# Last two blocks of a fused attention and feed-forward kernel: copies and sums on ScalarE, the old sums through TensorE, and two branches placed ahead of them

## What was changed

For blocks 6 and 7 ScalarE, in place of VectorE, copies the flipped features and makes the sums. The old content of `y_sum` is brought into PSUM by a product with the identity matrix, and the projection accumulates onto it. The projections of blocks 5, 6 and 7 write to banks 0, 1 and 2. TensorE projects block 6 before it flips block 7; block 5's projection comes behind the products of group 13. TensorE and ScalarE read the flag and branch earlier: both of their bodies begin with the work of the last blocks, which thus stands in the program twice, and the short body lies behind the general one.

```diff
@@ -121,6 +121,8 @@
         return sub_bank(s)[:, P:2 * P]
 
     def project_area(s):
+        if s >= SUBS - 3:
+            return bank[:, s - (SUBS - 3), 0:P]
         return sub_bank(s)[:, 2 * P:3 * P]
 
     with nc.Block() as block:
@@ -147,7 +149,10 @@
 
 
             def store(first, end):
-                sp.wait_ge(sem["attention_added"], end)
+                if end > SUBS - 2:
+                    sp.wait_ge(sem["tail_added"], end - (SUBS - 2))
+                else:
+                    sp.wait_ge(sem["attention_added"], end)
                 sp.dma_start(io["out"][:, first * P:end * P], y_sum[:, first * P:end * P]).then_inc(sem["y_stored"], 16)
 
             sp.dma_start(x_nat[:, 0], x[0]).then_inc(sem["x_loaded0"], 16)
@@ -469,10 +474,6 @@
             flag = general["flagged"](dve)
             turn_outputs(SUBS - 2)
             turn_outputs(SUBS - 1)
-            features_out(SUBS - 2)
-            features_out(SUBS - 1)
-            add_attention(SUBS - 2)
-            add_attention(SUBS - 1)
             general["vector"](dve, flag, ahead)
 
 
@@ -539,6 +540,22 @@
                     act.wait_ge(sem["pv_done"], n - E_RING + 1)
                 nc.scalar.activation(probs[:, n % E_RING, half].rearrange("p g m -> p (g m)"), score_slot(2 * n + half).rearrange("p g n -> p (g n)"),
                                      ACT.Exp, bias=mem["shift"][:, 0:1], scale=SCORE_SCALE).then_inc(sem["exp_done"], 1)
+
+            def last_features(s):
+                act.wait_ge(sem["o_flipped"], s + 1)
+                act.wait_ge(sem["projected"], s - 1)
+                nc.scalar.activation(o_feat[:, 0, (s % 2) * P:(s % 2 + 1) * P], flip_area(s), ACT.Identity).then_inc(sem["tail_copied"], 1)
+
+
+            def last_sums(s):
+                act.wait_ge(sem["projected"], s + 1)
+                nc.scalar.activation(y_sum[:, s * P:(s + 1) * P], project_area(s), ACT.Identity, bias=mem["bias_u"]).then_inc(sem["tail_added"], 1)
+
+
+            def last_blocks():
+                for s in (SUBS - 2, SUBS - 1):
+                    last_features(s)
+                    last_sums(s)
 
             act.wait_ge(sem["ones_ready"], 1)
             load_table(ACT.Silu)
@@ -571,7 +588,7 @@
             for n in range(GROUPS):
                 for half in range(2):
                     exponents(n, half)
-            general["scalar"](act)
+            general["scalar"](act, last_blocks)
 
 
         @block.tensor
@@ -710,6 +727,8 @@
                     pe.wait_ge(sem["v_out"], s + 1)
                     if s < 2:
                         pe.wait_ge(sem["ff_added"], s + 1)
+                    elif s == SUBS - 1:
+                        pe.wait_ge(sem["o_copied"], s - 1)
                     else:
                         pe.wait_ge(sem["attention_added"], s - 1)
                 for c in range(CHUNKS):
@@ -728,9 +747,27 @@
 
             def project(s):
                 pe.wait_ge(sem["o_copied"], s + 1)
-                if s + 2 < SUBS:
+                if s == SUBS - 3:
+                    pe.wait_ge(sem["exp_done"], 2 * GROUPS - 2)
+                else:
                     pe.wait_ge(sem["v_out"], s + 3)
                 nc.tensor.matmul(project_area(s), mem["wu"], o_feat[:, 0, (s % 2) * P:(s % 2 + 1) * P], start=True, stop=True).then_inc(sem["projected"], 1)
+
+            def old_sums(s):
+                pe.wait_ge(sem["exp_done"], 2 * GROUPS)
+                pe.wait_ge(sem["ff_added"], TILES)
+                nc.tensor.matmul(project_area(s), mem["ident"], y_sum[:, s * P:(s + 1) * P], start=True, stop=False)
+
+
+            def project_onto_sums(s):
+                pe.wait_ge(sem["tail_copied"], s - (SUBS - 2) + 1)
+                nc.tensor.matmul(project_area(s), mem["wu"], o_feat[:, 0, (s % 2) * P:(s % 2 + 1) * P], start=False, stop=True).then_inc(sem["projected"], 1)
+
+
+            def last_blocks():
+                project_onto_sums(SUBS - 2)
+                flip_outputs(SUBS - 1)
+                project_onto_sums(SUBS - 1)
 
             pe.wait_ge(sem["zeros_set"], 1)
             warm_up(WARM_UPS, bank[:, 3])
@@ -768,25 +805,24 @@
             down(1)
             for n in range(2, GROUPS):
                 s, h = divmod(n, HALVES)
+                if n == GROUPS - 2:
+                    ahead = pe.mark_branch_hint_location()
                 pe.wait_ge(sem["exp_done"], 2 * n - 1)
                 scores(n, (0, 1))
-                if n == GROUPS - 1:
-                    project(SUBS - 3)
                 weighted_values(n - 2)
                 if h == 0 and s >= 2:
                     values(s)
                     flip_outputs(s - 2)
                 if h == 1 and 2 <= s < SUBS - 1:
                     project(s - 2)
-            ahead = pe.mark_branch_hint_location()
+            project(SUBS - 3)
             weighted_values(GROUPS - 2)
             weighted_values(GROUPS - 1)
+            flag = general["flagged"](pe)
             flip_outputs(SUBS - 2)
-            flag = general["flagged"](pe)
-            flip_outputs(SUBS - 1)
-            project(SUBS - 2)
-            project(SUBS - 1)
-            general["tensor"](pe, flag, ahead)
+            old_sums(SUBS - 2)
+            old_sums(SUBS - 1)
+            general["tensor"](pe, flag, ahead, last_blocks)
 
 
 
@@ -832,7 +868,7 @@
             pool.memset(values, 1.0).then_inc(s_("ones_set"), 1)
 
 
-    def tensor(pe, flag, ahead):
+    def tensor(pe, flag, ahead, last_blocks):
 
         def up(k, u, b):
             if k >= 1:
@@ -904,8 +940,9 @@
                 pe.wait_ge(s_("attention_added"), s)
             nc.tensor.matmul(ring[:, 3, 0:P], mem["wu"], o_feat, start=True, stop=True).then_inc(s_("projected"), 1)
 
-        pe.br_eq(flag, 0, on_true="tensor_end", on_false="tensor_general").branch_hint(ahead)
+        pe.br_eq(flag, 0, on_true="tensor_last", on_false="tensor_general").branch_hint(ahead)
         with nc.body("tensor_general", valid_engines=[pe.engine]):
+            last_blocks()
             for k, (u, b) in enumerate(units):
                 up(k, u, b)
             for n, (layer, u, b) in enumerate(hidden_layers):
@@ -917,12 +954,17 @@
                 if n % per_sub == per_sub - 1:
                     project(s)
             pe.br("tensor_end")
+        with nc.body("tensor_last", valid_engines=[pe.engine]):
+            last_blocks()
+            pe.br("tensor_end")
         nc.switch_bb("tensor_end")
 
 
-    def scalar(act):
+    def scalar(act, last_blocks):
         flag = flagged(act)
-        with act.If(flag != 0):
+        act.br_eq(flag, 0, on_true="scalar_last", on_false="scalar_general")
+        with nc.body("scalar_general", valid_engines=[act.engine]):
+            last_blocks()
             for k, (u, b) in enumerate(units):
                 act.wait_ge(s_("up_done"), k + 1)
                 nc.scalar.activation(gate_out, ring[:, 0], ACT.Silu, scale=scales[:, b:b + 1]).then_inc(s_("silu_done"), 1)
@@ -937,6 +979,11 @@
                 for c in range(CHUNKS):
                     nc.scalar.activation(row_probs[:, c], ring[:, 0, c * POS:(c + 1) * POS], ACT.Exp, bias=mem["row_shift"][:, c:c + 1], scale=SCORE_SCALE
                                          ).then_inc(s_("exp_done"), 1)
+            act.br("scalar_end")
+        with nc.body("scalar_last", valid_engines=[act.engine]):
+            last_blocks()
+            act.br("scalar_end")
+        nc.switch_bb("scalar_end")
 
 
     def vector(dve, flag, ahead):
@@ -1017,7 +1064,7 @@
         "var_ready ones_ready pick_ready stats_done moments_done rstd_ready normed transposed xn_hi_done xn_full_done xn_lo_done up_rounded w_rounded "
         "q_product q_added q_high_done q_low_done turned moved0 moved1 moved2 moved3 ones_set squared largest_done largest_flipped peak_done peak_spread shift_ready "
         "weights_judged up_done silu_done gated gated_high_done gated_high_pool gated_low_done gated_low_pool hidden_done gelu_done high_done last_high_done low_done down_done ff_added "
-        "v_done v_out scores_done exp_done pv_done o_turned o_inverted o_normed o_flipped o_copied projected attention_added "
+        "v_done v_out scores_done exp_done pv_done o_turned o_inverted o_normed o_flipped o_copied projected attention_added tail_copied tail_added "
         "worst_ready worst_flipped flag_steps flag_ready").split()
 
 GENERAL_SEMS = [f"general_{n}" for n in (
```

## The program it belongs to

```python
xn = layernorm(x)                       # x: 32 x 256 x 128, no gain, no bias
q = xn @ wq.T + bq                      # keys and values are q as well
qh = q.reshape(16, 32, 256, 8)          # a plain reshape: 16 "heads" of 256 positions
attn = softmax(qh @ qh.T / sqrt(128))
attention = (attn @ qh).reshape(32, 256, 128) @ wu.T + bu
h = silu((xn @ w1.T) * s1) * ((xn @ w2.T) * s2)   # 512 wide, ternary weights
h = gelu((h @ h1.T) * s_h1)
h = gelu((h @ h2.T) * s_h2)
out = x + attention + (h @ w3.T) * s3
```

## The kernel as it stood

| what | us |
|---|---|
| median of 3 runs (97.05 to 97.47) | 97.11 |
| the profiled execution's own time | 97.42 |
| its span on the slowest core (94.4 to 95.6 over the cores) | 95.6 |
| busy: TensorE matmul | 86.1 (90%) |
| busy: ScalarE | 68.1 (71%) |
| busy: VectorE | 64.5 (67%) |
| chain that ended last: TensorE | 78% of the span |

### Profiler output for the unedited kernel

How to read it: one execution, slowest core, us unless ns; L and a number is a source line. 1 busy time by engine, 2 the same in 40 slices (tenths; PEclk the granted TensorE clock), 3 DMA queues, 4 the chain that set the end, 5 groups by cost and what they waited for, 6 DMA issues and landing times.

```text
span 95.6 us, 1778 instructions; the slowest of 8 cores (94.4 to 95.6 us)
## 1 busy us (share of the span) xinstructions
PE 86.1 (90%) x660; PEld 59.5 (62%) x660; DVE 64.5 (67%) x141; ACT 68.1 (71%) x90; POOL 22.4 (23%) x35
## 2 busy tenths in 40 slices
PE   3987999999999999999999989799999999999520
PEld 3754577768887888787867664465646556556210
DVE  2177888899596999697353793339696786446730
ACT  6002468999995777567354999999999999996000
POOL 4046479992009995000000000000000000000000
PEclk9999999999999999999999999999999999999997
DMA  2998999200000050500000018100523326202020
GB/s 38 219 209 272 277 349 309 93 0 0 7 0 0 3 219 0 219 0 3 7 0 0 0 55 314 70 0 7 219 82 137 149 77 240 89 7 65 3 62 7
DMA packets 3837, 9.10 MB, mean 95 GB/s; under 512 B 368, under 2 KB 1264, under 8 KB 3568
## 3 DMA queue, kind: packets, MB, share of 16 engines
q1 hardware_dynamic: 3824, 8.94, 28.5%
HBM read 4.22 MB, written 0.52 MB: 50 GB/s over the span
## 4 chain that ended last, share of the span: by engine, by line
PE 78%; ACT 6%; DVE 4%; DMA 4%; issue 3%; POOL 1%; DVEq 0%; POOLq 0%
PE bank L640 32%; PE bank L719 15%; PE bank L616 8%; PE bank L701 7%; PE bank L687 4%; DMA rows<-in_x 4%; PE bank L733 4%; ACT probs L540 3%; PE bank L655 2%; PE bank L588 2%; PE bank L599 2%; PE bank L726 1%; ACT L483 1%; POOL rstd L179 1%; DVE stats L251 1%
## 5 line engine op out<-in xcount | busy, mean ns | idle before, releaser
L540 ACT ACTIVATE probs<-bank,shift 128x1024 f32<-128x1024 f32 x32 | 32.8, 1121 | 0.3
L719 PE MATMUL bank<-probs,v_aug 128*32 128x256 f32 x256 | 16.7, 384 | 0.5
L522 ACT ACTIVATE bank<-bank,small 128x512 f32<-128x512 f32 x16 | 10.6, 662 | 8.8 <-PE bank L640 8.8
L640 PE MATMUL bank<-up_hi,w_hi 128*128 128x512 f32 x32 | 13.0, 407 | 0.0
L640 PE MATMUL bank<-mid_hi,w_hi 128*128 128x512 f32 x32 | 13.0, 407 | 0.0
L640 PE MATMUL bank<-mid_lo,w_hi 128*128 128x512 f32 x32 | 12.6, 394 | 0.0
L640 PE MATMUL bank<-up_lo,w_hi 128*128 128x512 f32 x32 | 12.6, 393 | 0.0
L719 PEld LDWEIGHTS bank<-probs,v_aug 128*32 128x32 f32 x256 | 7.3, 109 | 5.4 <-issue 1.4
L302 DVE TENSOR_TENSOR up_lo<-bank,up_hi 128x512 fp32r<-128x512 f32 x8 | 5.5, 688 | 4.8 <-ACT up_hi L531 4.8
L376 DVE STREAM_TRANSPOSE o_tok<-bank 128x512 f32<-128x512 f32 x8 | 5.7, 710 | 3.5 <-PE bank L719 3.5
L582 PE MATMUL bank<-mid_lo 128*128 128x512 f32 x16 | 6.1, 547 | 1.5 <-DVE mid_lo L244 1.5
(11 more groups left out here) (82 smaller groups left out, 143.7 us busy)
## 6 DMA issues: line engine op xcount, KB each, us to landing
raw<-in_weights SPq DMA_DIRECT2D x2, 1024.0 KB, 10.1
mid_hi<-rows SPq DMA_DIRECT2D x4, 512.0 KB, 3.2
xn_hi<-rows SPq DMA_DIRECT2D x2, 512.0 KB, 2.9
xn_lo<-rows SPq DMA_DIRECT2D x2, 512.0 KB, 2.9
raw<-in_weights SPq DMA_DIRECT2D x3, 256.0 KB, 6.1
rows<-in_x SPq DMA_DIRECT2D x2, 256.0 KB, 3.6
y_sum<-in_xT SPq DMA_DIRECT2D x1, 512.0 KB, 9.7
out_T<-y_sum SPq DMA_DIRECT2D x3, 128.0 KB, 2.9
```

The costliest lines, as they stand in the source:

```text
L522: nc.scalar.activation(hidden_bank(n), hidden_bank(n), ACT.Gelu, scale=scales[:, (2 + layer) * KB + b:(2 + layer) * KB + b + 1]).then_inc( ...
L540: nc.scalar.activation(probs[:, n % E_RING, half].rearrange("p g m -> p (g m)"), score_slot(2 * n + half).rearrange("p g n -> p (g n)"), A ...
L640: last = nc.tensor.matmul(hidden_bank(n), w_hi[:, at + i * HID:at + i * HID + P], h[:, u, i], start=(i == 0 and part == 0), stop=(i == KB ...
L719: last = nc.tensor.matmul(out, v_aug[:, s % 2, h, c, g], probs[:, n % E_RING, g // 2, g % 2, c * POS:(c + 1) * POS], start=(c == 0), stop= ...
```

## A guess before measuring

It took one dependent chain, from ScalarE's last exponentials to the last sum, as the bound. About 0.35 us off the products, but ScalarE's branch delaying block 7's flip 0.45 us, made the kernel 0.35 us longer: 97.4 us, between 96.6 and 98.8.

## On the chip

Change in run time: -1.5%.

| | before | after |
|---|---|---|
| median, us (6 runs each) | 97.24 (97.05 to 97.47) | 95.90 (95.44 to 96.69) |
| profiled execution, us | 97.42 | 95.69 |
| span of the slowest core, us | 95.6 | 93.9 |
| last exponential to last sum's end, mean of 8 cores | 4.30 | 4.23 |
| last sum's end to end of span, mean of 8 cores | 3.37 (2.90 to 3.68) | 1.98 (1.93 to 2.03) |

The ratio is 0.9846, with a 95% interval of 0.9805 to 0.9887 (the two medians alone give 0.986). The two lower lines of the table were read on every core from the timeline and the core's span, which is given to 0.1 us, so a single one is good to 0.05: 0.07 us came from the chain of work on the engines, 1.39 us from the stretch in which only the last stores are under way.

A forecast was written before the change was run, and what follows sets the result against it.

The forecast's parts named there:

- that the last store and the program's end follow the last sum at an unchanged length: Behind the last sum at 91.92 us: the last store and program's end follow, their length left alone by the change.
- That the rows of instruction packets matter only as a delay to the engine that branches: At ScalarE's branch: instruction packets, 3.0 us for three, 1.0 us each, counted towards its 2 to 2.5 us.
- ScalarE's branch costs 2 to 2.5 us and so holds block 6's copy until 90.0 us: ScalarE's unhinted jump over a long body: 2 to 2.5 us, so block 6 is copied at about 90.0, not 89.2.
- Projecting block 6 before flipping block 7 delays block 7 by 0.45 us: On TensorE: block 6's projection ends near 90.8 us, and block 7's flip starts then, 0.45 us later than before.
- The old sums: Added on TensorE: the old sums of two blocks, each about 0.5 us like a projection.
- Taking block 5's projection out from ahead of the last products gives 0.35 us: Without that 0.46 us projection ahead, TensorE's last 48 products end at best at 88.54 us, not 88.92: about 0.35 us.
- the case of the hidden fetch: Branch target there in time, or ScalarE's slack from 87.62 to 89.14 us covers it: block 7's flip at 89.98, kernel 96.7.
- The copy of the flipped features and the sum cost ScalarE about what they cost VectorE: Last blocks: ScalarE's copy and sum should take about as long as VectorE's.

## Looking back

### Why the prediction was wrong

It forecast 97.4 us, 0.3 us slower, with a range down to 96.6; the kernel took 95.90 us, 1.3 us faster. The main cause is that TensorE and VectorE now branch 1.6 to 1.7 us earlier, so that the packets which bring their next instructions no longer meet the last store of the output.

- **The step that failed: that the last store and the program's end follow the last sum at an unchanged length.** The prediction put this change at nothing, without a reason. The stretch took 3.37 us on the mean of the cores before and 1.98 us after, 1.39 us less. Before, TensorE branched at 91.0 us and VectorE at 91.6, when the last two stores were being issued, at 91.4 and 91.95; a 16 KB packet of instructions and an 8 KB one then shared the DMA engines with the stores, and one DMA engine's share of them (18 of 288 packets) landed at 94.7 us, 1.4 us after the rest, having begun when the 16 KB packet ended. On every core SyncE, which waits for the store, was the last engine to leave, so it was the store that set the end.
  After, the branches come 1.7 and 1.6 us earlier, at 89.3 and 90.0 us. The last store landed 1.2 us behind the last sum on every core. With TensorE's branch held until the output was stored and VectorE's left out, and nothing else changed, the kernel before ran at 0.9885 of its time, 1.15 us faster; with only VectorE's branch put back behind the last sum, the kernel after ran at 1.0075 of the kernel before; with TensorE's and ScalarE's branches put back behind their work, at 1.0050. So the greater distance of the last two stores, 1.2 us in place of 0.5, is not what gave the gain: the first of these kernels has the 0.5, the other two the 1.2.
  The Trainium skill, in "Runtime: NRT & Kernel Launch" under "Instruction fetch mechanics", says that a sequencer fetches its instructions over a DMA queue of its own, and that a taken branch whose target lies outside the loaded window forces a fetch. The fetch agrees with this trace, where an instruction packet follows each branch by 0.6 to 2 us in both kernels; but those behind ScalarE's and VectorE's branches stand both under q14, so a queue for each engine is not shown. "DMA: Bandwidth & Descriptors", under "Queues, rings and completion order", says that a DMA engine takes turns between queues at packet granularity. That one engine's share alone is late, and goes on when the instruction packet ends, agrees with it; that with VectorE's branch put back the share was held up to 1.3 us ahead of a packet of 0.3 us does not follow from it.
- **That the rows of instruction packets matter only as a delay to the engine that branches.** The prediction had the queue's line in its hands, worked 1.0 us per packet out of it, and charged it to ScalarE's instructions. It didn't ask what else those DMA engines were carrying. The row was of q8, the queue whose 16 KB packet follows TensorE's branch; behind ScalarE's comes an 8 KB packet on q14, of some 0.5 us.
- **ScalarE's branch costs 2 to 2.5 us and so holds block 6's copy until 90.0 us.** The size was about right, 2.6 us, in part by luck, as it was built on another engine's packet: the branch was issued at 86.1 us, the next instruction of ScalarE came at 88.7. The start was wrong. ScalarE reads the flag and branches while its last exponentials still run, not behind them at 87.6, so the fetch is hidden. The prediction named that case, and put 96.7 us on it. The copy of block 6 started at 89.44, right behind its flip, and ScalarE had idled 1.76 us for that flip.
- **Projecting block 6 before flipping block 7 delays block 7 by 0.45 us.** (Its own sum then gives a last sum 0.45 us later; it forecast with 0.35.) It didn't: the flip of block 7 started 2.64 us behind the last exponential, before 2.71. The old sums took 0.62 us in all for both blocks, not 0.5 each, so TensorE was free in time.
- **Taking block 5's projection out from ahead of the last products gives 0.35 us.** It gave 0.13: the products ended 1.26 us behind the last exponential before and 1.13 after. The estimate took a third of a stretch of 2.77 us, 0.92; the last 16 products took 1.07 us from their first weight load. VectorE passed on only 0.07 of the 0.13. Its sum of block 5 and its flag read (0.54 us) now stand right ahead of the turn of block 6, which began at 87.69 us though its products had ended at 86.5, and VectorE was still at block 6 when block 7's products ended. The chain on the engines became 0.07 us shorter in all. With an unchanged length behind the last sum the kernel would have taken some 97.2 us (an estimate, 97.24 less 0.07), so the case of the hidden fetch, 96.7, was 0.5 us too fast in its chain.
- **The copy of the flipped features and the sum cost ScalarE about what they cost VectorE.** Right: 0.28 and 0.37 us against 0.28 and 0.35.

### What to carry to other kernels

The time behind the last instruction of the critical chain is part of the kernel: read SyncE's wait for the last store and the DMA queues of that stretch, and look for instruction packets beside it. Where an engine must jump near the end, let it jump while other work still covers the fetch (1.3 us less here), or only when the output has landed (1.15 us less). A flag read and a branch placed in the instruction stream ahead of a wait run early (ScalarE's branch at 86.1 us, while its exponentials ran to 87.7), so duplicating a short piece of work in both bodies can be cheaper than jumping behind it: the kernel after took 95.90 us, and 98.17 with that work standing once, ahead of the branches.

### What the runs showed of the hardware

- An 8 KB instruction packet of 0.3 us can cost a 64 KB store 2 us: with VectorE branching behind the last sum, the packets of 15 DMA engines had landed 1.25 us behind that sum, and the last engine's ended up to 3.3 us behind it. On all eight cores that engine's packets began within 0.02 us of the instruction packet's end. What holds it ahead of the packet itself was not found.
- The two last stores issued back to back, 0.4 us apart, hardly hinder each other: on the five cores whose last store no instruction packet held up, the last landed 1.3 us after its issue, where a store alone took 1.2.
- TensorE, with a hint given well ahead, was at its next instruction 0.5 to 0.7 us behind the start of its branch in the kernel before and 0.4 to 0.5 us in the kernel after; VectorE, with a hint too, took 2.4 to 2.9 us in the kernel before. ScalarE, with none, took 2.4 to 2.6 us in the kernel after. No run takes a hint away, so what a hint is worth is not shown, and why VectorE's didn't help is open.
